# An 8-batch scan, projection and attention kernel: the attention's closing steps become a stream of their own, the last batch gets more PSUM banks and a second set of probability buffers, and the order of the stack transfers changes

### What does this kernel compute?

```python
x = x + deltanet(_layernorm(x))      # 8 heads, 2 states each, gated linear recurrence over 512 tokens
x = x + _layernorm(x) @ sign(weight).T

# attention: 16 heads of width 8, causal
qkv = _layernorm(x) @ qkv_w.T + qkv_b
q, k = rope(q), rope(k)
scores = einsum("bhsd,bhtd->bhst", q, k) / sqrt(8)
probs = softmax(where(causal, -3.4e38, scores))
x = x + einsum("bhst,bhtd->bhsd", probs, v).reshape(B, S, D) @ proj_w.T + proj_b

x = x + _layernorm(x) @ sign(weight).T
```

### Which lines change?

- `cT`, `ctxt` and `xkT` get memory of their own. On TensorE and ScalarE the closing steps are a generator of their own (letter e); the first exponentials of a batch wait for the values that last read the same part of `pT`, not for the previous batch's end.
- In the last batch odd groups of four head pairs put their probabilities into `am`, `dec` and `qM`, which the scan has left; scores rotate over three and then five PSUM banks and are issued up to two and then four steps ahead; the values of the second half go to bank 4. VectorE copies the first half's `oT`, and the closing steps are split by half of the heads, not by half of the tokens. Batch 6 runs its closing steps in bank 2.
- The zeros of a stack are issued ahead of its copies. The SyncE queue waits, before it issues a batch's second stack, until its first has landed.
- All five order strings are new.

The order strings are cut to their first letters, the rest is whole.

```diff
--- before.py
+++ after.py
@@ -95,47 +95,47 @@
 PE_ORDER = (
-    "sxssssssssssssssmssssssssssssssssmsssssssmssmsmsmsssssmmsssssssssssssmsssmsmssmsssssssssssssssmssxsxxsxm"
...
+    "sxssssssmssssssssssssssssssmsssssssssssssmssmsmsmsssssmmsssssssssssssmsssmsmssmsssssssssssssssssxsxmxxsx"
...
-SP_ORDER = "nnxmmmmmmmmnxmmmmmmmxnmxammmmmmmxnmmxmmammmmxnmmxmmmmammxnmmxmmmmmmaxmmmmxmmammxmxmmmmmmmxamxaxa"
+SP_ORDER = "nxnmmmmmmmmnxmmmmmmmxnmxmmammmmmxnmxammmmmmmxnmxmmmmmammxnmxmammmmmmxmxmmmmmammxmmxmmmmmmxmxaxaa"
 
 
 def interleave(order, **rows):
@@ -258,9 +258,9 @@
         xk = sb("xk", [P, 2, C, D])
         marks_tok = pT[:, 2, 0:MARKS].bitcast(BF16).rearrange("p (s r) -> p s r", s=2)
         marks = pT[0:MARKS, 3, 0:T].bitcast(BF16).rearrange("p (s t) -> p s t", s=2)
-        cT = pT[:, 0, 0:T]
-        ctxt = pT[:, 1, 0:T].rearrange("p (c d) -> p c d", d=D)
-        xkT = pT[:, 2, 0:T]
+        cT = sb("cT", [P, T])
+        ctxt = sb("ctxt", [P, C, D])
+        xkT = sb("xkT", [P, T])
 
 
         consts_in = sem("consts_in")
@@ -373,6 +373,7 @@
         probs_ready = sem("probs_ready")
         pv_ps = sem("pv_ps")
         ot_ready = sem("ot_ready")
+        ot_first = sem("ot_first")
         ctx_ps = sem("ctx_ps")
         ctx_ready = sem("ctx_ready")
         ct_ps = sem("ct_ps")
@@ -402,10 +403,49 @@
 
 
         def max_banks(b):
-            return (BK_MAX,) if b < B - 1 else (BK_MAX, BK_E, BK_G, BK_Y)
-
-        def score_banks(b):
-            return BK_SC if b < B - 1 else BK_SC + (BK_MID,)
+            return (BK_MAX,) if b < B - 1 else (BK_MAX, BK_E, BK_G)
+
+        def score_bank(b, n):
+            if b < B - 1:
+                return BK_SC[n % 2]
+            if n < 2 * NE:
+                return (BK_SC + (BK_MID,))[n % 3]
+            return (BK_SC + (BK_MID, BK_E, BK_G))[n % 5]
+
+
+        def values_bank(b, g):
+            return BK_MAX if b == B - 1 and g >= 2 else BK_PV
+
+
+        def end_bank(b):
+            return BK_Y if b == B - 2 else BK_PV
+
+        def context_bank(b, cc):
+            return BK_Y if b == B - 1 and cc == 0 else end_bank(b)
+
+        def bank_left_by(b, n):
+
+            return max((m for m in range(n) if score_bank(b, m) == score_bank(b, n)), default=None)
+
+
+        def scores_issued(b, n):
+            if b < B - 1 or n == 4 * NE - 1:
+                return min(n + 2, 4 * NE)
+            return min(n + (3 if n < 2 * NE - 2 else 5), 4 * NE)
+
+
+        def probs(b, g, kt):
+            width = T - kt * P
+            if b < B - 1 or g % 2 == 0:
+                return pT[:, :, P_OFF[kt]:P_OFF[kt] + width]
+            if kt == 0:
+                return am.rearrange("p s h j t -> p (s h j t)").rearrange("p (m n) -> p m n", n=width)
+            if kt == 1:
+                return dec.rearrange("p s h t -> p (s h t)")[:, 0:4 * width].rearrange("p (m n) -> p m n", n=width)
+            room = qM.rearrange("p h n -> p (h n)")
+            if kt == 2:
+                return room[:, 0:4 * width].rearrange("p (m n) -> p m n", n=width)
+            return room[:, 4 * 2 * P:4 * 2 * P + 4 * width].rearrange("p (m n) -> p m n", n=width)
 
 
         def residues_aside(b):
@@ -497,14 +537,17 @@
                         sp.wait_ge(spilled, b * 96 + 96)
                     if f >= RING:
                         sp.wait_ge(sc_ps, (f - RING + 1) * 2 * NE)
+
+                    if f % 2 == 1:
+                        sp.wait_ge(stacked[(f - 1) % RING], ((f - 1) // RING + 1) * N_STACK)
+                    sp.dma_start(qs[K_MAX:K_ALL, f % RING, :, :].rearrange("p h (c t) -> p (h c) t", t=P), zeros
+                                 ).then_inc(stacked[f % RING], 16)
                     heads = slice(HH * (f % 2), HH * (f % 2) + HH)
                     for side, (dst, copies) in enumerate(((qs, Q_COPIES), (ks, K_COPIES))):
                         for row, part, n in copies:
                             sp.dma_start(dst[row:row + n * DA, f % RING, :, :],
                                          parts_dram[side, part:part + n, :, heads].rearrange("p d h t -> (p d) h t")
                                          ).then_inc(stacked[f % RING], 16)
-                    sp.dma_start(qs[K_MAX:K_ALL, f % RING, :, :].rearrange("p h (c t) -> p (h c) t", t=P), zeros
-                                 ).then_inc(stacked[f % RING], 16)
 
             def maxima(b):
                 if b == 0:
@@ -822,32 +865,41 @@
                         if n == 0 and b == 0:
                             for place in range(RING):
                                 act.wait_ge(marks_in[place], 32)
-                        if g >= 1:
+                        if b == B - 1 and g >= 1:
+                            if g >= 2:
+                                act.wait_ge(pv_ps, b * 16 + 4 * (g - 2) + kt + 1)
+                        elif g >= 1:
                             act.wait_ge(pv_ps, b * 16 + 4 * (g - 1) + kt + 1)
-                        elif k == 0 and b > 0:
-                            act.wait_ge(ffn_attn, b)
+                        elif b > 0:
+                            act.wait_ge(pv_ps, (b - 1) * 16 + 12 + kt + 1)
                         act.wait_ge(sc_ps, b * 4 * NE + n + 1)
-                        act.activation(pT[:, c0:c0 + m, P_OFF[kt]:P_OFF[kt] + width],
-                                       ps[:, score_banks(b)[n % len(score_banks(b))], 0:m * width].rearrange("p (m n) -> p m n", n=width),
+                        act.activation(probs(b, g, kt)[:, c0:c0 + m, :],
+                                       ps[:, score_bank(b, n), 0:m * width].rearrange("p (m n) -> p m n", n=width),
                                        ACT.Exp, scale=SCALE).then_inc(probs_ready, 1)
                         if g == 2 and k == 2:
                             yield
+                            if b == B - 1:
+                                continue
                             act.wait_ge(pv_ps, b * 16 + 8)
                             if b > 0:
                                 act.wait_ge(ctx_ps, b * 2)
                             act.activation(oT[:, 0, :], ps[:, BK_PV, :], ACT.Copy).then_inc(ot_ready, 1)
                 yield
                 act.wait_ge(pv_ps, b * 16 + 16)
-                act.activation(oT[:, 1, :], ps[:, BK_PV, :], ACT.Copy).then_inc(ot_ready, 1)
+                if b == B - 1:
+                    act.wait_ge(ctx_ps, b * 2)
+                act.activation(oT[:, 1, :], ps[:, values_bank(b, 3), :], ACT.Copy).then_inc(ot_ready, 1)
+
+            def end(b):
                 yield
                 act.wait_ge(ct_ps, b + 1)
-                act.activation(cT, ps[:, BK_PV, :], ACT.Copy).then_inc(ct_ready, 1)
+                act.activation(cT[:, :], ps[:, end_bank(b), :], ACT.Copy).then_inc(ct_ready, 1)
                 yield
                 act.wait_ge(xkt_ps, b + 1)
-                act.activation(xkT, ps[:, BK_PV, :], ACT.Copy).then_inc(xkt_ready, 1)
+                act.activation(xkT[:, :], ps[:, end_bank(b), :], ACT.Copy).then_inc(xkt_ready, 1)
 
             interleave(ACT_ORDER, n=over_batches(norm), s=over_batches(scan), m=over_batches(mid), x=over_batches(maxima),
-                       a=over_batches(attn))
+                       a=over_batches(attn), e=over_batches(end))
 
         @block.tensor
         def _(pe):
@@ -1134,17 +1186,15 @@
                     place = f % RING
                     if n % (2 * NE) == 0:
                         pe.wait_ge(mstacked, f * 48 + 48)
-                    banks = score_banks(b)
-                    if n >= len(banks):
-                        pe.wait_ge(probs_ready, b * 4 * NE + n + 1 - len(banks))
-                    elif n >= len(BK_SC):
-                        pe.wait_ge(va_ready, B)
-                    elif b > 0:
+                    left = bank_left_by(b, n)
+                    if left is not None:
+                        pe.wait_ge(probs_ready, b * 4 * NE + left + 1)
+                    elif n < len(BK_SC) and b > 0:
                         pe.wait_ge(probs_ready, b * 4 * NE + n + 1 - len(BK_SC))
                     width = T - kt * P
                     for i in range(m):
                         h = 4 * (g % 2) + c0 + i
-                        o = ps[:, banks[n % len(banks)], i * width:(i + 1) * width]
+                        o = ps[:, score_bank(b, n), i * width:(i + 1) * width]
                         own_tile = slice(kt * P, (kt + 1) * P)
                         mm = pe.matmul(o[:, 0:P], ks[0:K_DIAG, place, h, own_tile], qs[0:K_DIAG, place, h, own_tile],
                                        start=True, stop=True, skip_group_check=True)
@@ -1157,14 +1207,16 @@
                     last = max(k for k, e in enumerate(EXP_GROUPS) if e[0] == kt)
                     pe.wait_ge(probs_ready, b * 4 * NE + g * NE + last + 1)
                     if kt == 0 and g == 0:
-                        if b > 0:
+                        if b == B - 1:
+                            pe.wait_ge(ot_ready, b * 2)
```

(110 more changed lines are left out.)

### Where does the old version spend its time?

How to read it: one execution, slowest core, us unless ns; L and a number is a source line. 1 busy time by engine, 2 the same in 40 slices (tenths; PEclk the granted TensorE clock), 3 DMA queues, 4 the chain that set the end, 5 groups by cost and what they waited for, 6 DMA issues and landing times.

```text
span 706.2 us, 16786 instructions
## 1 busy us (share of the span) xinstructions
PE 596.1 (84%) x6322; PEld 339.9 (48%) x6352; DVE 543.9 (77%) x1546; ACT 415.7 (59%) x885; POOL 216.0 (31%) x255
## 2 busy tenths in 40 slices
PE   3686876889899998989899998998998987898874
PEld 2344434344554654456445554555555544344423
DVE  5677776798888988898799889987899679666602
ACT  3654644455686468647775678565866573454661
POOL 4251640353234423334233513261236110000100
PEclk9988889699999999999999999999999999789995
DMA  3000946000540054004600333015301440441000
GB/s 114 0 2 1 137 99 96 2 19 9 106 87 2 26 106 86 1 11 92 116 2 9 89 64 58 9 56 88 54 8 58 70 69 10 91 78 26 17 1 15
DMA packets 24914, 35.07 MB, mean 50 GB/s; under 512 B 4857, under 2 KB 22265, under 8 KB 22521
## 3 DMA queue, kind: packets, MB, share of 16 engines
q1 hardware_dynamic: 24834, 34.01, 25.4%
HBM read 22.85 MB, written 8.39 MB: 44 GB/s over the span
## 4 chain that ended last, share of the span: by engine, by line
PE 41%; DVE 27%; DMA 9%; ACT 8%; issue 8%; POOL 5%; SPq 2%; DVEq 0%; ACTq 0%; POOLq 0%
DVE mrow L1614 8%; DMA qs<-consts_bf 7%; PE ps L1166 7%; PE ps L863 5%; PE ps L1118 4%; DVE qkf L1564 3%; PE ps L943 3%; PE ps L1149 3%; PE ps L1152 3%; ACT pT L830 3%; PE ps L1120 2%; SPq L503 2%; PE ps L858 2%; ACT qM L688 2%; DMA scratch<-parts 2%
## 5 line engine op out<-in xcount | busy, mean ns | idle before, releaser
L1614 DVE TENSOR_REDUCE mrow<-ps 128x1 f32<-128x384 f32 (+3 forms) x352 | 221.4, 635 | 71.7 <-PE ps L1120 69.3
L830 ACT ACTIVATE pT<-ps 128x512 f32<-128x512 f32 (+1 forms) x352 | 184.9, 558 | 108.4 <-PE ps L1152 97.3
L1118 PE MATMUL ps<-ks,qs 72*128 72x128 bf16 (+2 forms) x384 | 101.6, 285 | 25.8 <-DVE mrow L1614 24.4
L1166 PE MATMUL ps<-pT,va 128*32 128x512 f32 (+3 forms) x1024 | 97.1, 456 | 7.5 <-ACT pT L830 6.8
L1120 PE MATMUL ps<-ks,qs 123*128 123x128 bf16 x512 | 91.6, 225 | 9.1 <-DMA qs<-consts_bf 6.1
L1152 PE MATMUL ps<-qs,ks 75*128 75x256 bf16 (+2 forms) x384 | 94.7, 277 | 0.0
L1149 PE MATMUL ps<-qs,ks 123*128 123x128 bf16 x512 | 89.9, 225 | 4.9 <-ACT pT L830 3.1
L596 POOL TENSOR_TENSOR spread<-state,cst 128x144 f32<-128x144 f32 x112 | 47.9, 448 | 124.9 <-DVE state L1468 90.6
L1118 PEld LDWEIGHTS ps<-ks,qs 72*128 72x128 bf16 x384 | 36.8, 98 | 94.5 <-DVE mrow L1614 85.1
L1149 PEld LDWEIGHTS ps<-qs,ks 123*128 123x128 bf16 x512 | 45.5, 99 | 65.1 <-ACT pT L830 35.9
L584 POOL TENSOR_TENSOR xe<-lpart,hot 96x1024 bf16<-96x1024 bf16 x32 | 60.3, 1894 | 38.3 <-DVE lpart L1425 38.3
(11 more groups left out here) (197 smaller groups left out, 1067.9 us busy)
## 6 DMA issues: line engine op xcount, KB each, us to landing
ks<-scratch SPq DMA_DIRECT2D x48, 192.0 KB
scratch<-parts SPq DMA_DIRECT2D x48, 128.0 KB, 1.7
qs<-scratch SPq DMA_DIRECT2D x32, 128.0 KB
qs<-scratch SPq DMA_DIRECT2D x16, 192.0 KB
x<-x SPq DMA_DIRECT2D x8, 256.0 KB, 3.4
qs<-scratch SPq DMA_DIRECT2D x32, 64.0 KB
out<-xk SPq DMA_DIRECT2D x8, 256.0 KB, 2.4
qs<-pT SPq DMA_DIRECT2D x3, 384.0 KB, 10.0
```

The lines of the kernel that those rows point to most:

```text
L830: act.activation(pT[:, c0:c0 + m, P_OFF[kt]:P_OFF[kt] + width], ps[:, score_banks(b)[n % len(score_banks(b))], 0:m * width].rearrange("p ( ...
L1118: pe.matmul(o[:, 0:qt * P], qs[0:K_MAX, f % RING, h, own_tile], ks[0:K_MAX, f % RING, h, 0:qt * P], start=True, stop=True, skip_group_chec ...
L1166: mm = pe.matmul(ps[q:q + QUAD, BK_PV, kt * P:T], va_columns(b, kt, g, i), pT[:, i, P_OFF[kt]:P_OFF[kt] + T - kt * P], start=(kt == 0 and ...
L1614: dve.tensor_reduce(mrow[:, qt, h0:h0 + m], ps[:, max_banks(b)[n % len(max_banks(b))], 0:m * width].rearrange("p (m k) -> p m k", k=width) ...
```

### What were the times without the change?

| | |
|---|---|
| time, median of 2 runs | 710.07 us (704.47 to 715.67) |
| the profiled execution: time, span | 708.05 us, 706.2 us |
| mean granted TensorE clock | 0.946 of full speed |
| TensorE busy | 596.1 us (84%) |
| VectorE busy | 543.9 us (77%) |
| ScalarE busy | 415.7 us (59%) |
| GpSimd busy | 216.0 us (31%) |
| chain that ended last, by engine | PE 41%, DVE 27%, DMA 9%, ACT 8%, issue 8%, POOL 5% |

### What happened to the run time?

New time over old: 0.9916, so faster.

| | before | after |
|---|---|---|
| median | 708.96 us (26 runs) | 702.84 us (27 runs) |
| ratio, 95% interval | | 0.9916 (0.989 to 0.9941) |
| profiled execution: time, span | 708.05, 706.2 us | 699.81, 698.0 us |
| mean granted clock | 0.946 | 0.951 |

The account below looks back on a forecast made before the run. It took TensorE as the limit or close to it through the middle (45.67 of 50 us busy), and TensorE and ScalarE handing over in the last 30 us. Sum: 710 - 6 - 1.6 - 4 = 698 us, range 687 to 709 us.

Parts of the forecast that it names:

- The transfers: Stack transfers to landing: 9.31 us on the chain, but only 13.1 us of idle time laid to stacks; counted as zero.
- the middle of the kernel: All batches: exponentials no longer wait for the previous batch's end, batch 6's end leaves bank 7; 0.5 us per batch, 4 us.
- the tail: Last 30 us: second probability buffer and look-ahead save at most 2.4 us a group, two and a half groups, 6 us.
- Holding the second stack: SyncE queue, each batch: may bring the first stack in slightly earlier and the second in later; counted as zero.
- the rival: Held second stack some 5 us late in most batches, TensorE stalls 2 us in each of 8: 714 us; no separate chance.
- One context turn leaves the path: Closing steps, split by heads: first context bank turned during the last values, one turn with reciprocal and scaling saved, 1.6 us.

### Why was the prediction right, and which of its terms were not?

The forecast was 698 us from 710 (a gain of 12 us), with 687 to 709 us as the range; the median is 702.84 us beside 708.96, a gain of 6 us, and the ratio is 0.9916. The time lies in the range and on the forecast side, but that is luck: three terms were off, and the errors partly cancelled. The transfers, counted as nothing, cost 17.5 us; the middle of the kernel gave 12 us where 4 were forecast, the tail 11.3 us where 7.6 were. Had the transfers been worth nothing, as forecast, the time would have left the range on the fast side: with them put back the kernel took 684.55 us.

**The main cause of the outcome.** The change holds a gain of 22 to 23 us (707.73 to 684.55 us, 3.1%) and a loss of 17.5 us. The loss comes from one line, the place of a stack's zeros. (A stack is what TensorE reads for half a batch: eight large copies of q and k, and three rows of zeros.) With the stack's transfers put back as they were (zeros behind the copies, second stack not held) and all else kept, the kernel took 684.55 us, ratio 0.9689. With the zeros first and the second stack not held it took 702.06 us. In the kernel before, the same line moved alone cost 20 us (728.93 beside 708.46 us, ratio 1.0296).

**The transfers, for which it said "I count zero".** This step failed. It took the whole idle time laid to stacks before (13.1 us) as the measure of what transfers could do, and asked only whether one stack disturbs the other. But the landing of a first stack stood on the chain of waits of the kernel before in five of eight batches (from 103, 256, 333, 478 and 550 us), with 50.7 us together, and what it is later there delays what follows. The first stack of batch 2 lands 15.0 us after its first issue instead of 12.6, also with the second stack not held (14.9), and 12.2 us with the zeros last; the kernel before with the zeros first had 14.8 us. In the four batches in which a first stack is on the chain both of the changed kernel and of the one with the old transfers, it lands 1.3 to 2.8 us later. Outputs fell behind by 3.6, 8.3, 11.9, 15.2 and 15.2 us at batches 0, 1, 2, 4 and 5.

The DMA records of the traces show more of it. The 96 packets of 256 bytes that carry the zeros pass in 0.6 to 1.4 us in the kernel before, where they come last, and are spread over 2.1 to 2.4 us in the first stacks of the changed kernel, where they come first. The 144 packets of 8 KB of the copies then need 12.8 us from first to last in batch 2 instead of 10.0 us. Why they do is open. That the big copies are held up because they share DMA engines with the zeros is not shown: the records don't name the engine. The Trainium skill's page "DMA: Bandwidth & Descriptors", section "Why a DMA increments its semaphore by 16 and not by 1", says that a transfer issued by SyncE is split over the largest number of engines up to 16 that divides the slowest dimension of both its access patterns, always the lowest-numbered; by it the zeros, 3 rows, would sit on three engines that the copies use as well. The trace fits this in part: when the zeros come first, at most three of their packets are under way at one time. When they come last, up to six are, so the count proves nothing.

**Holding the second stack.** The forecast was that it "may bring the first in slightly earlier and the second in later; I count zero". The worth is right: 702.06 us without the wait and 702.84 with it, intervals overlapping. The reason is another. The wait hardly ever held anything: in the kernel before, the second stack already began 12.5 to 20.3 us after the first in seven of eight batches, when the first had landed or was about to, and in the changed kernel the queue stood 16.1 us in this wait, 11.5 of them in the first batch. So the rival, a second stack some 5 us too late in most batches (714 us), had no ground.

**The tail: 6 us by a second probability buffer and scores up to four steps ahead.** The tail is what follows the last issue of maxima. The size of the term was about right, one of its two causes was wrong. With a single set of buffers the kernel took 700.95 us, as with two, and the groups of values stayed 6.6 and 5.4 us apart. With two sets and one step of look-ahead it took 709.34 us, groups 8.0 us apart, tail 34.8 us instead of 27.2. These 7.6 us are the look-ahead's, 1.5 of them through the clock: three closing steps took 1.33, 1.11 and 2.07 us instead of 1.16, 0.66 and 1.16. The other 6.1 us stand against the 6 us forecast.

**One context turn leaves the path, 1.6 us.** The two context turns now stand as one of 1.44 us that ends in a single hand-over, and the first half no longer waits for its copy. From the first turn to the last projection's issue it is 692.82 - 685.78 = 7.0 us; in the kernel before with a full clock (idle slots filled) it was 694.91 - 687.02 = 7.9 us. That is 0.9 us, and 0.7 us more are the wait for the copy: 1.6 us, as predicted. This is read from the timelines; no kernel had this part alone undone.

**What the tail term left out: the granted clock.** In the kernel before TensorE was busy 10.59 of 15 us ahead of its closing steps, and the clock then fell to 1.2 GHz: 0.50 from 691.5 to 698 us. In the changed kernel it was busy 13.21 of 15 us, and the clock stayed at 2.4 GHz (1.00 from 685.8 to 694 us, its closing steps). With filler matmuls in the old kernel's idle slots the clock stayed at 1.00 and the tail shrank by 3.1 us. So the tail gave 11.3 us where 7.6 were predicted. The Trainium skill's page "TensorE: Matmul & The Clock Gate", section "What's actually happening", says that activity releases the throttle. The filled kernel agrees with it: 1.00 where the kernel before had 0.63, from 689 to 698 us.

**The middle: 4 us.** Too small by a factor of three, if the transfers are kept apart: with the old transfers the last maxima leave at 655.58 us instead of 667.75, 12 us earlier (profiles of like kernels differ by up to 4 us there). What in the new order of the engines gives this was not isolated. The reason that was given for it, exponentials freed from the previous batch's end, finds no support in the waits: in the kernel before no exponential waits for the closing projection (L863), only for its own scores. Whether that freedom made the new order possible was not tested.

### What carries over to other kernels?

When several transfers feed one wait, and that wait stands on the chain in many iterations, the order among them is worth measuring by itself: here 24 KB of zeros in 256-byte pieces were cheap behind the large copies, and the copies ended later when the zeros went first. As an estimate of the cost take the delay from first issue to landing times the iterations (here 2.8 us times 8 batches, 22 us, against 17.5 measured), and don't take the engine's idle time as the bound. A change made of several parts can be faster and still hide a part that costs more than the whole gain; putting back one part at a time finds it. Where two engines hand over to one another, try look-ahead first; a second buffer pays only if the consumer really leaves the first one late, and here it did not.

### What did the hardware show that was not expected?

- Three rows of zeros, 24 KB in 96 packets, put first made a stack of 1.2 MB land 2.4 us later (15.0 against 12.6 us); put last they passed in 0.6 to 1.4 us.
- Matmuls whose results nobody uses made a kernel no slower and its tail 3.1 us shorter, because the granted clock stayed at 2.4 GHz (1.00) through steps between which TensorE waits for other engines.
